# The last gated layer with its second weights stationary on column halves, and its gates broadcast through DRAM

## The diff under test

For the last layer the operands of the down product change places: the second weights of a block, 128 x 64, are stationary, and the 512 hidden columns move. The two blocks of an expert use the two column halves of the array and write to the two partition halves of one bank, out of three that take turns, so the result is turned: output columns on partitions, tokens along the free axis. Gates must then lie along the free axis and be the same on all partitions: they are turned by TensorE, copied out by ScalarE, stored to DRAM, and read back broadcast to 128 partitions, for each chunk in two transfers of four experts, into two buffers. VectorE adds the bias and multiplies with the gate in one operation of 512 elements, and adds to a turned sum in another. Once per chunk four products with a stacked pair of unit matrices add the two halves and bring the sum back to tokens on partitions, and VectorE adds it to h. Each chunk's rows are stored when they are done. The bias of the second product is also loaded turned, as a column per expert, and in the bucketed attention the steps of two helpers use one common semaphore instead of their own.

```diff
+        b2_t = sb("b2_t", [P, E1])
+        both_halves = sb("both_halves", [P, D])
...
+        NC = N // CH
+        CHUNK = TB * E1 * P
+        gate_t = big[:, 0:T * E1]
+        gate_bc = [x.rearrange("p (t e n) -> p t e n", t=TB, e=E1)
+                   for x in (big[:, 4096:4096 + CHUNK], arena[:, 0:CHUNK])]
+        acc_t = arena[:, CHUNK:CHUNK + 2 * CH].rearrange("p (a n) -> p a n", a=2)
+        mo_t = arena[:, CHUNK + 2 * CH:CHUNK + 4 * CH].rearrange("p (a n) -> p a n", a=2)
+        assert H1 == 2 * P and T * E1 == 2 * P and CHUNK + 4 * CH <= 3 * EC
...
+        tab_gate = nc.dram_tensor("tab_gate", [T * E1, P], F32, kind="Internal").ap()
...
+        OUT_T = (2, 3, 6)
...
+            load(b2_t[0:D, :], m1_b2.rearrange("e d -> d e"), "moe1_w_in", True)
...
-            sp.wait_ge(sem("h_final"), 1)
-            sp.dma_start(out.rearrange("s (q p) d -> p (s q) d", p=P), h[:, :, :]).then_inc(sem("out_written"), 16)
-            sp.wait_ge(sem("out_written"), 16)
+            sp.wait_ge(sem("gate_turned"), 1)
+            sp.dma_start(tab_gate.rearrange("(a n) p -> n a p", a=2),
+                         gate_t.rearrange("n (a p) -> n a p", a=2)).then_inc(sem("gate_out"), 16)
+            sp.wait_ge(sem("gate_out"), 16)
+
+            def gates_of(c):
+
+                rows = tab_gate[c * TB * E1:(c + 1) * TB * E1, :].rearrange("(a t e) n -> a t e n", a=1, e=E1)
+                for i, e in enumerate((0, E1 // 2)):
+                    sp.dma_start(gate_bc[c % 2][:, :, e:e + E1 // 2, :],
+                                 rows[:, :, e:e + E1 // 2, :].broadcast_to([P, TB, E1 // 2, P]))\
+                      .then_inc(sem(f"gates_in{c % 2}{i}"), 16)
+
+            def rows_out(c):
+
+                sp.wait_ge(sem("moe1_chunk"), c + 1)
+                sp.dma_start(out.rearrange("s (q p) d -> p (s q) d", p=P)[:, c * TB:(c + 1) * TB, :],
+                             h[:, c * TB:(c + 1) * TB, :]).then_inc(sem("out_written"), 16)
+
+            gates_of(0)
+            gates_of(1)
+            for c in range(2, NC):
+                sp.wait_ge(sem("moe1_summed"), c - 1)
+                gates_of(c)
+                rows_out(c - 2)
+            rows_out(NC - 2)
+            rows_out(NC - 1)
+            sp.wait_ge(sem("out_written"), 16 * NC)
...
+            seq_(dve.memset(b2_t[D:P, :], 0.0))
+            seq_(dve.tensor_tensor(both_halves[:, :], ident[:, 0:D], ident[:, D:P], ALU.add))
...
-                ins.then_inc(sem("lsh_shift_step"), 1)
-                dve.wait_ge(sem("lsh_shift_step"), 2 * i + 1)
-                dve.tensor_reduce(head_st[:, a, 0, :], s3, AX, ALU.max).then_inc(sem("lsh_shift_step"), 1)
-                dve.wait_ge(sem("lsh_shift_step"), 2 * i + 2)
+                seq_(ins)
+                seq_(dve.tensor_reduce(head_st[:, a, 0, :], s3, AX, ALU.max))
...
-            mlp_sum(h, b2_all[:, (E0 + 1) * D:NB2], E1, True, "moe1")
-            dve.memset(flags[:, 12:13], 0.0).then_inc(sem("h_final"), 1)
+            dve.memset(flags[:, 12:13], 0.0).then_inc(sem("gate_made"), 1)
+            loaded(dve, "moe1_w_in")
+
+            def moe1_expert(g):
+
+                c, e = divmod(g, E1)
+                dve.wait_ge(sem("moe1_out"), g + 1)
+                dve.wait_ge(sem(f"gates_in{c % 2}{2 * e // E1}"), 16 * (c // 2 + 1))
+                if e == 0 and c >= 2:
+                    dve.wait_ge(sem("moe1_fin"), c - 1)
+                dst = acc_t[:, c % 2, :] if e == 0 else mo_t[:, g % 2, :]
+                dve.scalar_tensor_tensor(out=dst.rearrange("p (t n) -> p t n", t=TB),
+                                         in0=bank[OUT_T[g % 3]][:, :].rearrange("p (t n) -> p t n", t=TB),
+                                         scalar=b2_t[:, e:e + 1], in1=gate_bc[c % 2][:, :, e, :],
+                                         op0=ALU.add, op1=ALU.mult).then_inc(sem("moe1_gated"), 1)
+                dve.wait_ge(sem("moe1_gated"), g + 1)
+                if e >= 1:
+                    seq_(dve.tensor_tensor(acc_t[:, c % 2, :], acc_t[:, c % 2, :], dst, ALU.add))
+                if e == E1 - 1:
+                    dve.memset(flags[:, 15:16], 0.0).then_inc(sem("moe1_summed"), 1)
+
+            def moe1_rows(c):
+
+                rows = h[:, c * TB:(c + 1) * TB, :]
+                dve.wait_ge(sem("moe1_fin"), c + 1)
+                dve.tensor_tensor(rows, rows, tiles(bank[7][:, 0:TB * D]), ALU.add).then_inc(sem("moe1_chunk"), 1)
+
+            for g in range(NC * E1):
+                moe1_expert(g)
+                if g % E1 == 3 and g > E1:
+                    moe1_rows(g // E1 - 1)
+            moe1_rows(NC - 1)
...
-            mlp(b1_1, E1, H1 // P, "moe1")
+            for b in range(NC * E1 * 2):
+                s = b % (2 * E1)
+                act.wait_ge(sem("moe1_hid_psum"), b + 1)
+                act.activation(hid[:, b % 4, :], bank[UP[b % 4]][:, :], ACT.Gelu, bias=b1_1[:, s:s + 1])\
+                   .then_inc(sem("moe1_hid"), 1)
+                if b == 1:
+                    act.wait_ge(sem("gate_psum"), 1)
+                    act.activation(gate_t, bank[7][:, 0:T * E1], ACT.Copy).then_inc(sem("gate_turned"), 1)
...
-            mlp(w1_1[:, :, :].rearrange("p e h -> p (e h)"), w2_1, E1, H1 // P, "moe1")
+
+            def moe1_up(g):
+
+                c, e = divmod(g, E1)
+                for u in range(2):
+                    half = slice(u * D, (u + 1) * D)
+                    mm(bank[UP[(2 * g + u) % 4]][:, :], w1_1[half, e, u * P:(u + 1) * P],
+                       xT_2[half, c * CH:(c + 1) * CH]).then_inc(sem("moe1_hid_psum"), 1)
+
+            def moe1_down(g):
+
+                e = g % E1
+                pe.wait_ge(sem("moe1_hid"), 2 * g + 2)
+                if g >= 3:
+                    pe.wait_ge(sem("moe1_gated"), g - 2)
+                for u in range(2):
+                    ins = mm(bank[OUT_T[g % 3]][u * D:(u + 1) * D, :], w2_1[:, 2 * e + u, :], hid[:, (2 * g + u) % 4, :])
+                ins.then_inc(sem("moe1_out"), 1)
+
+            def moe1_rows(c):
+
+                pe.wait_ge(sem("moe1_summed"), c + 1)
+                if c >= 1:
+                    pe.wait_ge(sem("moe1_chunk"), c)
+                for t in range(TB):
+                    ins = mm(bank[7][:, t * D:(t + 1) * D], acc_t[:, c % 2, t * P:(t + 1) * P], both_halves[:, :])
+                ins.then_inc(sem("moe1_fin"), 1)
+
+            moe1_up(0)
+            pe.wait_ge(sem("gate_made"), 1)
+            for a in range(2):
+                ins = pe.transpose(bank[7][:, a * P:(a + 1) * P],
+                                   gate[:, a * T // 2:(a + 1) * T // 2, :].rearrange("p t e -> p (t e)"), ident[:, :])
+            ins.then_inc(sem("gate_psum"), 1)
+            for g in range(NC * E1):
+                if g + 1 < NC * E1:
+                    moe1_up(g + 1)
+                moe1_down(g)
+                if g % E1 == 2 and g > E1:
+                    moe1_rows(g // E1 - 1)
+            moe1_rows(NC - 1)
...
```

More of the change, by code:

```diff
@@ L290, in _ @@
             sp.dma_start(tab_dst[N:N + 1, :], pad_row[:, :]).then_inc(sem("tables_out"), 16)
-            sp.wait_ge(sem("h_final"), 1)
-            sp.dma_start(out.rearrange("s (q p) d -> p (s q) d", p=P), h[:, :, :]).then_inc(sem("out_written"), 16)
-            sp.wait_ge(sem("out_written"), 16)
+            sp.wait_ge(sem("gate_turned"), 1)
[21 more added lines that the diff above has]
+            sp.wait_ge(sem("out_written"), 16 * NC)
         LOADS = {"tokens_in": 4, "attn_w_in": 2, "gat_w_in": 6, "b2_in": 3, "moe0_w_in": 4, "lsh_w_in": 10,
-                 "fc_w_in": 4, "moe1_w_in": 6, "edges_in": 1}
+                 "fc_w_in": 4, "moe1_w_in": 7, "edges_in": 1}
         def loaded(eng, name):
@@ L979, in lsh_add @@
                 s3 = score[:, a, :].rearrange("p (h m) -> p h m", m=M)
-                step3 = sem("lsh_add_step")
                 dve.wait_ge(sem("lsh_exp"), i + 1)
[L982 to L985, removed]
+                seq_(dve.tensor_reduce(head_st[:, a, 1, :], s3, AX, ALU.add))
+                seq_(dve.reciprocal(head_st[:, a, 2, :], head_st[:, a, 1, :]))
                 dve.wait_ge(sem("lsh_att"), i + 1)
                 o3 = mout[:, a, 0:2 * D].rearrange("p (h d) -> p h d", d=DH)
-                dve.tensor_tensor(o3, bank[7][:, 0:2 * D].rearrange("p (h d) -> p h d", d=DH),
-                                  bc(head_st[:, a, 2, :], DH), ALU.mult).then_inc(step3, 1)
-                dve.wait_ge(step3, 3 * i + 3)
+                seq_(dve.tensor_tensor(o3, bank[7][:, 0:2 * D].rearrange("p (h d) -> p h d", d=DH),
+                                  bc(head_st[:, a, 2, :], DH), ALU.mult))
                 rows = xn[:, 2 * i:2 * i + 2, :].rearrange("p t c -> p (t c)")
```

## The program it belongs to

```
TOP_K = 2
B, L, D, H, E = (8, 1024, 64, 256, 8)
...
scores = x @ Wg + bg
for e in range(E):
    hidden = gelu(x @ W1[e] + b1[e])            # 64 -> 256
    out   += g[..., e] * (hidden @ W2[e] + b2[e])   # 256 -> 64
h = h + out
```

## Where the time went without the edit

| what | value |
|---|---|
| time, median of 3 runs (lowest to highest) | 1090.62 us (1090.32 to 1093.13) |
| profiled execution: its own time, its span | 1088.71 us, 1086.9 us |
| TensorE busy, share of the span | 799.2 us, 74% |
| VectorE busy | 737.8 us, 68% |
| ScalarE busy | 358.9 us, 33% |
| DMA, mean over the span | 10 GB/s |
| mean granted TensorE clock | 0.753 of full speed |
| TensorE busy between 900 and 1070 us of the span | 170.00 of 170 us, clock 1.00 |
| VectorE busy between 920 and 1060 us | 59.49 of 140 us |
| ScalarE busy between 920 and 1060 us | 59.07 of 140 us |

### Profiler output for the unedited kernel

How to read it: one execution, slowest core, us unless ns; L and a number is a source line. 1 busy time by engine, 2 the same in 40 slices (tenths; PEclk the granted TensorE clock), 3 DMA queues, 4 the chain that set the end, 5 groups by cost and what they waited for, 6 DMA issues and landing times.

```text
span 1086.9 us, 12061 instructions
## 1 busy us (share of the span) xinstructions
PE 799.2 (74%) x4519; PEld 583.7 (54%) x4522; DVE 737.8 (68%) x1227; ACT 358.9 (33%) x681; POOL 181.9 (17%) x233
## 2 busy tenths in 40 slices
PE   0956777765828989997619627599565859999996
PEld 0742555644626665666507526366434627777775
DVE  3967999999958999997477862467825154444443
ACT  0115222222335444444024320123253424444442
POOL 3000000000047777777400000000000000000000
PEclk9656566665557999999769855555588569999999
DMA  7300000000051011111100000000000000000001
GB/s 203 61 0 1 0 1 0 1 1 0 1 21 8 8 9 9 8 9 8 6 0 1 1 0 1 0 1 1 0 1 1 1 0 2 1 1 1 1 1 39
DMA packets 32361, 11.08 MB, mean 10 GB/s; under 512 B 27378, under 2 KB 31794, under 8 KB 31922
## 3 DMA queue, kind: packets, MB, share of 16 engines
q1 hardware_dynamic: 27186, 8.67, 4.4%
q0 software_dynamic: 5120, 1.65, 2.3%
HBM read 8.80 MB, written 1.51 MB: 9 GB/s over the span
## 4 chain that ended last, share of the span: by engine, by line
PE 48%; DVE 21%; POOL 16%; issue 8%; ACT 5%; DMA 1%; DVEq 0%; POOLq 0%; ACTq 0%
PE bank L1182 28%; PE bank L1415 15%; POOL arena L390 10%; POOL x L390 6%; DVE arena L508 3%; DVE arena L507 2%; PE bank L1193 2%; DVE mx L592 2%; DVE tmp L455 1%; DVE stat L450 1%; PE bank L1472 1%; DVE stat L459 1%; ACT xT L1040 1%; ACT xT L1039 1%; DVE xn L465 1%
## 5 line engine op out<-in xcount | busy, mean ns | idle before, releaser
L1415 PEld LDWEIGHTS bank<-w,spread 128*128 128x128 f32 x1280 | 148.9, 192 | 62.2 <-DVE mout L907 52.6
L1415 PE MATMUL bank<-w,spread 128*128 128x64 f32 x1280 | 159.6, 278 | 2.9 <-ACT spread L1145 2.7
L1145 ACT ACTIVATE spread<-bank,b 128x512 f32<-128x512 f32 x160 | 100.9, 683 | 130.5 <-PE bank L1182 130.4
L390 POOL DMA_INDIRECT arena<-tab_src,e_idx x104 | 110.7, 1064 | 31.7 <-issue 31.7
L907 DVE TENSOR_TENSOR mout<-bank,b_all 128x256 f32<-128x256 f32 x96 | 40.6, 423 | 110.1 <-PE bank L1415 109.7
L1182 PE MATMUL bank<-xn,spread 128*128 128x64 f32 x256 | 56.2, 411 | 49.4 <-ACT spread L1077 49.4
L1182 PE MATMUL bank<-xT,w 64*128 64x512 f32 x320 | 90.6, 645 | 0.0
L1182 PEld LDWEIGHTS bank<-xn,spread 128*128 128x128 f32 x256 | 53.2, 317 | 66.7 <-ACT spread L1077 66.7
L507 DVE TENSOR_TENSOR arena<-arena 128x1024 f32<-128x1024 f32 x66 | 80.6, 1221 | 1.2
L508 DVE TENSOR_TENSOR arena<-arena 128x1024 f32<-128x1024 f32 x66 | 80.4, 1218 | 0.0
L1352 PE MATMUL bank<-spread 128*128 128x320 f32 (+10 forms) x240 | 66.8, 438 | 15.1 <-DVE spread L818 15.1
(11 more groups left out here) (307 smaller groups left out, 1402.0 us busy)
## 6 DMA issues: line engine op xcount, KB each, us to landing
spread<-in_x SPq DMA_DIRECT2D x1, 2048.0 KB
e_idx<-in_L_ffn_edge_index SPq DMA_DIRECT2D x1, 2048.0 KB, 12.1
arena<-tab_src,e_idx POOLq DMA_INDIRECT x104, 2.7
w<-in_L_ffn_W SPq DMA_DIRECT2D x3, 512.0 KB, 7.8
out_h<-h SPq DMA_DIRECT2D x1, 1024.0 KB, 6.2
x<-tab_src,e_idx POOLq DMA_INDIRECT x56, 2.4
w<-in_L_ffn_W SPq DMA_DIRECT2D x3, 128.0 KB, 7.8
tab_src<-src_rows SPq DMA_DIRECT2D x1, 320.0 KB, 8.7
```

What stands on the lines that cost most here:

```text
L390: pool.indirect_dma_start(out=src_w(c // G)[:, c % G, :], out_offset=None, in_=tab_src, in_offset=bass.IndirectOffsetOnAxis(ap=e_idx[:, 0, ...
L1145: act.activation(hid[:, g % 4, :], bank[UP[g % 4]][:, :], ACT.Gelu, bias=b1[:, s:s + 1])\
L1415: ins = pe.matmul(o[:, t * D:(t + 1) * D], hid[:, g % 4, t * P:(t + 1) * P], w2[:, s, :], start=(k == 0 and t == 0), stop=(k == HB - 1), s ...
```

## Expected

The prediction took TensorE to bound the gated last layer; -55 + 9 + 8 - 4 = -42 us gave 1048 us, put at 1050 us for a slower clock, 8 times in 10 between 1039 and 1078 us.

## Measured

Run time went down by 4.0%.

| | before | after |
|---|---|---|
| time, median of 3 runs (lowest to highest) | 1090.62 us (1090.32 to 1093.13) | 1047.94 us (1046.86 to 1048.95) |
| ratio of the times, 95% interval | | 0.9602 (0.9575 to 0.9629) |
| profiled execution: its own time, its span | 1088.71 us, 1086.9 us | 1046.86 us, 1044.7 us |
| end of the gates to the end of the span | 883.81 to 1086.9: 203.1 us | 889.43 to 1044.7: 155.3 us |
| start of the span to the end of the gates | 883.81 us | 889.43 us |

With a second set of runs (the last experiment), the ratio was 0.9558 (0.9525 to 0.9592).

What follows compares the result with a forecast made beforehand.

Steps and rivals of the forecast that it cites:

- Bound: Gated last layer: TensorE sets the pace before and after; VectorE needs only about 1.6 us per expert.
- Price of an expert: Last layer, up and down products: 2.99 us falls to 2.13 us if column halves overlap; 64 experts save 55 us.
- Bringing the sums back: Last layer: eight added groups of products on TensorE's path, about 1.1 us each, cost 9 us.
- Start: Start of last layer: gates through DRAM, 4.1 + 6.2 us, some 6 us hidden; with turn and copy 8 us.
- slower clock: After the wait at the last layer's start: the reason for saying 1050 us instead of 1048 us.
- End: End of the kernel: storing 128 KB instead of 1 MB last saves about 4 us.
- The sum: Whole change: -55 + 9 + 8 - 4 = -42 us, or 1048 us.
- The rival: Down products: column halves run serially, pair 1.8 us, only 8 us saved, 1095 us; no own chance, same 0.05, slower 0.09.

Runs made afterwards that it cites:

- the last experiment: The changed kernel, nothing further altered, measured again beside the kernel before on the same chip: 1044.87 us against 1093.74 us, ratio 0.9558.

## Looking back

### Why the prediction was right in the time, and which of its terms were off

The main cause is that two 512-column products on the two 64-column halves of the array run at the same time. The two down products of one expert, a pair, take 1.01 us, and their four instructions (two for each fp32 product) start two by two, within 0.01 us of each other. With both products put on one half, and the same number of products and weight loads, they start one at a time, 0.43 us apart or more, the pair takes 1.86 us, and the kernel takes 1096.37 us, 0.3% more than before the change. So exchanging stationary and moving operand alone saves little here (1.93 to 1.86 us per pair), and the overlap is 0.85 of the 0.92 us that an expert saves. The Trainium skill says this of tiles of the array in "TensorEngine Tiling (Array Packing)", Tiling Modes, Key Properties: "Different tiles can execute LdWeights and Matmul in parallel". The trace agrees: 1.01 us on two halves against 1.86 us on one.

- **Bound.** The prediction took TensorE as the engine that sets the pace, before and after. That held: an expert went from 2.99 to 2.07 us, while VectorE's two operations take 0.75 + 0.69 us, 1.51 us with the gaps, and wait for TensorE.
- **Price of an expert.** 2.13 us was forecast by taking the overlap of the row halves over to the column halves; it was 2.07 us. The term for 64 experts was 55 us and measured 64 x 0.92 = 59 us.
- **Bringing the sums back.** Eight groups of products that add the halves and turn the sum back were forecast at 9 us; seven of them lie among the experts at 1.03 us each, 7.2 us, and the eighth at the end.
- **Start.** The forecast was 8 us for the gates' way through DRAM with turn and copy, less what three free banks hide, and 2 us more for a slower clock. TensorE waited 3.8 us. Two pieces were priced too high. The two transfers took 1.80 + 6.97 us from issue to landing instead of 4.1 + 6.2 us. The turn and copy, for which about 3.7 of the 8 us are left, ran almost wholly beside the first up products and GELUs: the gates' store was issued 5.1 us after the flag that marks them as made, the first down product started 4.9 us after it. The wait then lowered the granted clock from 1.00 to 0.50, which cost 2.7 us against the 2 us added, and the first down product came 1.0 us earlier after the flag than before (4.9 against 5.9 us). Together 5.5 us instead of 10. With TensorE kept busy by 16 filler products through the wait, the pairs behind it took 1.01 us instead of 1.9 us.
- **End.** The forecast was a gain of 4 us, for 128 KB stored last instead of 1 MB. Transfers of these sizes in the trace of before (6.2 us for the 1 MB store, 4.1 us for a 128 KB load) give only about 2 us; the store itself did go from 6.2 to 2.0 us. From the end of the last down product (1078.67 us before, 1038.86 us after) to the end of the span it is 8.2 us before and 5.8 us after, so 2.4 us are gained with the eighth summing group in it. The summing groups and the end together were forecast at +5 us and measured +4.8 us.
- **The sum.** -58.9 + 7.2 + 5.5 - 2.4 = -48.6 us, against 47.8 us less from the flag to the end of the span. The prediction's -42 us, or -40 with the 2 us for the clock, was thus 6 to 8 us too small for the layer: about 4 us in the experts and 4.5 us in the start. That 1050 us came so near to the first median, 1047.94 us, is in part luck: in the pair of profiles taken with it the stages ahead of the layer ran 5.6 us later, at a lower granted clock. The edits in those stages cost nothing (ratio 1.0000, 0.9986 to 1.0015, with these edits alone), and in a second comparison the change took 48.9 us off.
- **The rival.** Column halves one after the other were priced at 1095 us. Column halves overlap, so it did not come true, but the price was right: forced onto one half, the kernel took 1096.37 us. The prediction drew it from 128-column bf16 products on 32-column quarters of the array, which take 64 ns each on average. Looked at one by one in the trace of before, those products speak against it: they start four at a time, one on each quarter and within about 0.01 us (433.45, 433.66, 433.89, 434.12 us), so 64 ns is the share of one in a group of four. What sets the 0.23 us from one group to the next stays open.

In the trace the granted clock fell from 1.00 to 0.50, from 2.4 to 1.2 GHz, behind the wait of 3.8 us. The Trainium skill, "TensorE: Matmul & The Clock Gate", Part 1, says that the array runs at 1.2 GHz when idle or cold and at 2.4 GHz when busy. The trace agrees here: 1.9 us a pair behind the wait, 1.01 us where the wait was filled.

### What to carry to other kernels

A product with 64 output columns leaves half of the array unused. Two such fp32 products with 512 moving columns, one per column half and issued back to back, took 1.01 us here instead of 1.86 us, and the price of the pair without overlap shows what the rearrangement alone is worth. Values that must lie along the free axis and equal on all partitions can come broadcast through DRAM at 2 MB per chunk of 17 us without a wait. But the first of them came 14 us after the gates were made, 8.8 us of it the two transfers, so plan work for TensorE in that time. Filler products kept the clock up here; a gain in the kernel's time was not resolved in four runs. Before a few microseconds are put down to a change, compare the time from a flag just ahead of the changed stage to the end.

### What was not expected of the hardware

The short wait at the start cost almost as much again in clock as in idle time: 3.8 us idle, then 2.7 us for three pairs at half clock, while a wait of 1.2 us, in the kernel with both products on one column half, left the next pair at full clock. The length of a wait alone does not decide: after 1.85 us idle, the last summing group ran at full clock in the change (1.10 us) and at half in the kernel with the filler products (1.97 us). The stages ahead of the last layer, with nearly the same work, ended between 883.8 and 891.6 us in the six profiles.
